# Decoder layer on one core: cross attention on 64x64 array tiles, self attention in groups of four heads, and a new order of the steps

### Which function is being tuned?

```python
x = x + self_attention(layernorm(x))          # 16 heads of 16, causal, Wq Wk Wv Wm with biases
x = x + cross_attention(ctx, layernorm(x))    # 4 heads of 64; latents = layernorm(x)
x = x + experts(layernorm(x))                 # 8 experts, top 2, capacity 768, 256 -> 1024 -> 256

# cross_attention(x=ctx, latents, mask)
xn = layernorm(x, ln_x_g, ln_x_b)
ln = layernorm(latents, ln_l_g, ln_l_b)
q = ln @ Wq.T
kv = concatenate([xn @ Wkv.T, ln @ Wlkv.T], axis=1)      # 1601 context keys, then 512 latent keys
k, v = kv[..., :256], kv[..., 256:]
attn = softmax(where(mask, rmsnorm(q, qn_g) * 64**-0.5 @ rmsnorm(k, kn_g).T, -max))
out = (attn @ v) @ Wo.T + bo
```

### Which lines change?

- Cross scores and cross sums both run as four products on 64x64 tiles of the array. The scores of one head are split by halves of the 128 keys. The sums are split by halves of the keys too and gather in two banks, which VectorE adds once for each pair of heads. The bank that held the self sums is gone; self sums now use the two general product banks.
- Where a step of self attention stands ahead of a cross step, the waits of the cross step are made ahead of the last product of the self step. Where none stands ahead, in a looped section, one matmul of a single column is put in.
- Self attention goes in four groups of four heads: ten maximum units, a transposition and a trip through DRAM for that group, ten score units, sums. The groups are spread over the 34 cross units.
- The parts of queries and keys lie in DRAM by feature of the head, with the 16 heads of a feature behind one another; the columns of Wq and Wk are reordered on VectorE before the loop, and their biases are loaded in 16 pieces each.
- Statistics, normalisation and transposition of the next context go in four pieces late in the cross units. The context's keys, and the statistics and normalisation of the next latents, move from the opening to the tail of the section before. Three of the value products move to the head of the opening.

```diff
--- before.py
+++ after.py
...
 
-    opening = [("l_stats", 0), ("c_k", 0), ("c_k", 1), ("l_norm", 0), ("x_base", 0), ("load", 0), ("l_T", 0), ("l_k", 0),
-             ("s_stats", 0), ("l_k", 1), ("l_sq", 0), ("s_norm", 0), ("l_q", 0), ("s_T", 0), ("s_q", 0), ("s_q", 1),
-             ("l_qss", 0), ("s_rest", 0), ("s_rest", 1), ("l_qn", 0)]
+    opening = [("c_v", 0), ("c_v", 1), ("c_v", 2), ("x_base", 0), ("load", 0), ("l_T", 0), ("l_k", 0), ("s_stats", 0),
+               ("l_k", 1), ("s_norm", 0), ("l_sq", 0), ("s_T", 0), ("s_q", 0), ("s_q", 1), ("l_q", 0), ("s_rest", 0),
+               ("s_rest", 1), ("l_qss", 0), ("l_v", 0), ("s_parts", 0), ("s_parts", 1), ("l_qn", 0)]
     for k in range(4):
-        opening += [("c_v", k), ("l_ss", k)]
-    opening += [("l_sq", 1), ("s_parts", 0), ("s_parts", 1), ("l_v", 0)]
-    for k in range(3):
-        opening += [("c_v", 4 + k), ("l_ss", 4 + k)]
-    opening += [("l_v", 1), ("l_ss", 7), ("l_qT", 0), ("s_v", 0)]
+        opening += [("c_v", 3 + k), ("l_ss", k)]
+    opening += [("l_sq", 1), ("l_v", 1), ("l_qT", 0), ("s_v", 0)]
+    opening += [("l_ss", 4 + k) for k in range(4)]
     for k, (name, i) in enumerate(opening):
         put(k - 100, name, i)
     for u in range(-AHEAD, NXU):
         if u + AHEAD < NXU:
             put(u, "x_scores", u + AHEAD)
-        if u >= 0:
-            put(u + 0.1, "x_sums", u)
-    for k, name in enumerate(("sc_stats", "sc_norm", "sc_T")):
-        put(CONTEXT_AT + CONTEXT_PACE * k, name)
-    for i in range(NSU):
-        put(MAX_AT + i * MAX_PACE, "s_max", i)
-    put(MAX_AT + NSU * MAX_PACE, "s_maxT")
-    scores_at = [SCORES_AT + i * SCORES_PACE if i < IN_CROSS else NXU + (i - IN_CROSS) * LATE_PACE for i in range(NSU)]
-    scores_at = [x + i // 10 * (SUMS_LAG + 0.2) for i, x in enumerate(scores_at)]
-    for i in range(NSU):
-        put(scores_at[i], "s_scores", i)
-    for k in range(H // HEADS_UP):
-        put(scores_at[10 * k + 9] + SUMS_LAG, "s_sums", k)
-        put(scores_at[10 * k + 9] + SUMS_LAG + HEAD_LAG, "s_head", k)
+        if 0 <= u < NXU - AHEAD:
+            put(u, "x_sums", u)
+    for k in range(NGROUP):
+        first = MAX_AT + k * GROUP_PACE
+        for i in range(GROUP):
+            put(first + i * GROUP_PACE / GROUP, "s_max", GROUP * k + i)
+        put(first + GROUP_PACE, "s_maxT", k)
+        first += GROUP_PACE + SCORES_LAG
+        pace = (GROUP_PACE - SUMS_LAG) / GROUP
+        for i in range(GROUP):
+            put(first + i * pace, "s_scores", GROUP * k + i)
+        put(first + (GROUP - 1) * pace + SUMS_LAG, "s_sums", k)
+        put(first + (GROUP - 1) * pace + SUMS_LAG + HEAD_LAG, "s_head", k)
+    units = [at_ for at_, name, _ in plan if name in ("s_max", "s_scores")]
+    for u in range(NXU - AHEAD, NXU):
+        put(min(at_ for at_ in units if at_ > u) + 0.001, "x_sums", u)
     for hp in range(XH // 2):
         put((hp + 1) * KT - 1 + HEAD_LAG, "x_head", hp)
-    for k, name in enumerate(("x_T", "x_out", "r_stats", "r_norm", "r_T", "r_logits", "r_best")):
-        put(NXU + 1 + TAIL_PACE * k, name)
-    put(PLACES_AT, "r_places")
-    for k, name in enumerate(("s_outT", "s_out")):
-        put(200 + k, name)
+    for name, at_ in TAIL:
+        put(at_, *name) if isinstance(name, tuple) else put(at_, name)
+    for k in range(PIECES):
+        put(CONTEXT_AT + k, "sc_stats", k)
+        put(CONTEXT_AT + PIECES + k, "sc_norm", k)
+        for ch in range(C):
+            put(CONTEXT_AT + PIECES + 0.5 + k + 0.2 * ch, "sc_T", ch * PIECES + k)
     order = sorted(plan, key=lambda x: x[0])
     return [(name, i) for _, name, i in order if ("s" if name[0] == "s" or name == "load" else "x") in STAGES[kind]]
 
 
-CONTEXT_AT, CONTEXT_PACE = 0.6, 1.5
-MAX_AT, MAX_PACE = 4.0, 0.42
-SCORES_AT, SCORES_PACE, SUMS_LAG = 23.5, 0.5, 0.8
-IN_CROSS, LATE_PACE = 20, 0.7
-HEAD_LAG, TAIL_PACE, PLACES_AT = 1.3, 2.2, 51.0
-
-PRODUCTS = {"l_T": C, "sc_T": C * -(-CT // 4), "l_q": T // 2, "s_T": C, "s_q": C, "s_v": T // 2, "l_qT": C,
+CONTEXT_AT = 25.3
+MAX_AT, GROUP_PACE, SCORES_LAG, SUMS_LAG, HEAD_LAG = 2.3, 6.5, 3.0, 0.8, 1.3
+TAIL = [("x_T", 35.0), ("x_out", 36.5), ("r_stats", 38.0), ("r_norm", 39.5), (("sc_k", 0), 39.6), ("s_outT", 41.0),
+        ("s_out", 42.0), ("sl_stats", 42.1), ("r_T", 42.5), ("r_logits", 43.0), ("sl_norm", 43.5), (("sc_k", 1), 44.0),
+        ("r_best", 45.0), ("r_places", 46.0)]
+
+PRODUCTS = {"l_T": C, "sc_T": 1, "l_q": T // 2, "s_T": C, "s_q": C, "s_v": T // 2, "l_qT": C,
             "s_max": 1, "s_maxT": 1, "x_T": C, "s_head": 1, "x_head": 2, "x_out": T // 2, "r_T": C, "r_logits": 1,
-            ("l_ss", 0): 1, ("l_ss", 4): 1, "r_places": 1, "s_outT": C, "s_out": T // 2}
-SCORES = {"x_scores": 2, "s_scores": 1, "c_k": -(-SCP // 512), "c_v": 1, "l_k": 1, "l_v": 1}
+            "s_sums": 1, ("l_ss", 0): 1, ("l_ss", 4): 1, "r_places": 1, "s_outT": C, "s_out": T // 2}
+SCORES = {"x_scores": 2, "s_scores": 1, "sc_k": -(-SCP // 512), "c_v": 1, "l_k": 1, "l_v": 1}
 PIECES = 4
+PART = -(-CT // PIECES)
+
+COL_TILES, ROW_TILES = 2, 2
+OFF_PE = ("load", "x_base", "s_stats", "s_norm", "s_rest", "s_parts", "sc_stats", "sc_norm",
+          "sl_stats", "sl_norm", "l_sq", "l_qss", "l_qn", "r_stats", "r_norm", "r_best")
+PRODUCT_SIGNALS = {**PRODUCTS, "s_sums": HEADS_UP}
+SCORE_SIGNALS = {**SCORES, "x_scores": 2 * COL_TILES}
 
 
...
             "resid": dram("resid", (B, S, D), F32),
-            "parts": dram("parts", (2, 3, D, S), BF16),
+            "parts": dram("parts", (2, 3, P, C, S), BF16),
             "maxima": dram("maxima", (H * T, P), BF16),
         }
...
         G = lambda i: psum[:, i % NG, :]
-        O = {"s": psum[:, NG, :], "x": psum[:, NG + 1, :]}
-        SX = lambda i: psum[:, NG + 2 + i % NS, :]
+        SUMS = [psum[:, NG + r, :] for r in range(ROW_TILES)]
+        SX = lambda i: psum[:, NG + ROW_TILES + i % NS, :]
...
         for n in ("Wq", "Wk", "Wv", "Wm"):
-            LOADS.append((w_self[n][:], a["L0_attn_" + n].rearrange("(c p) n -> p c n", p=P)))
+            dst = by_head[n] if n in by_head else w_self[n][:]
+            LOADS.append((dst, a["L0_attn_" + n].rearrange("(c p) n -> p c n", p=P)))
         for n in ("bq", "bk"):
-            LOADS.append((b_self[n][:], a["L0_attn_" + n].rearrange("(c p) -> p c", p=P)))
+            v = a["L0_attn_" + n].rearrange("(h c d) -> d h c", c=C, d=HS)
+            for d in range(HS):
+                LOADS.append((b_self[n][d * (H // C):(d + 1) * (H // C), :], v[d]))
         for n, src in (("bv", "L0_attn_bv"), ("bm", "L0_attn_bm"), ("bo", "L0_xattn_bo")):
             LOADS.append((spread[n][:], a[src].partition_broadcast(P)))
...
                                     sp.wait_ge(rested.sem, rested.of(sec.s, 2 + qk_ + 1))
-                                sp.dma_start(scratch["parts"][qk_, j, :, :].rearrange("(c p) s -> p c s", p=P),
-                                             part[qk_][:, j, :, :]).then_inc(stored.sem, 16)
+                                sp.dma_start(scratch["parts"][qk_, j, :, :, :], part[qk_][:, j, :, :]
+                                             ).then_inc(stored.sem, 16)
                         sp.wait_ge(stored.sem, stored.of(sec.s, 6 * 16))
                         for qk_, order in enumerate((Q_PARTS, K_PARTS)):
                             for j, p in enumerate(order):
                                 sp.dma_start(stack[qk_][j * HS:(j + 1) * HS, :, :],
-                                             scratch["parts"][qk_, p, :, :].rearrange("(h d) s -> d h s", d=HS)
+                                             scratch["parts"][qk_, p, :, :, :]
+                                             .rearrange("(d h) c s -> d (h c) s", d=HS)
                                              ).then_inc(stacked.sem, 16)
                     elif name == "s_maxT":
                         sp.wait_ge(g_taken.sem, g_taken.at(sec, TOOK[sec.kind][name, i]))
-                        sp.dma_start(scratch["maxima"], nmaxT[:]).then_inc(max_out.sem, 16)
-                        sp.wait_ge(max_out.sem, max_out.of(sec.s, 16))
-                        sp.dma_start(stack[0][MAXROW:MAXROW + 1, :, :], scratch["maxima"]
-                                     .rearrange("(a h t) p -> a h (t p)", a=1, h=H)).then_inc(max_in.sem, 16)
+                        h0 = i * HEADS_UP
+                        mine = scratch["maxima"][h0 * T:(h0 + HEADS_UP) * T, :]
+                        sp.dma_start(mine, nmaxT[:]).then_inc(max_out.sem, 16)
+                        sp.wait_ge(max_out.sem, max_out.of(sec.s, 16 * (i + 1)))
+                        sp.dma_start(stack[0][MAXROW:MAXROW + 1, h0:h0 + HEADS_UP, :],
+                                     mine.rearrange("(a h t) p -> a h (t p)", a=1, h=HEADS_UP)).then_inc(max_in.sem, 16)
                     elif name == "r_stats":
                         sp.wait_ge(g_taken.sem, g_taken.at(sec, TOOK[sec.kind]["x_out", 0]))
```

(193 more changed lines are left out.)

56 lines of the change are left out of this document (30 added, 26 removed).

### Where does the old version spend its time?

How to read it: one execution, slowest core, us unless ns; L and a number is a source line. 1 busy time by engine, 2 the same in 40 slices (tenths; PEclk the granted TensorE clock), 3 DMA queues, 4 the chain that set the end, 5 groups by cost and what they waited for, 6 DMA issues and landing times. The chain is left out here.

```text
span 2335.0 us, 30153 instructions
## 1 busy us (share of the span) xinstructions
PE 1990.7 (85%) x10098; PEld 1115.6 (48%) x10098; DVE 1125.5 (48%) x2344; ACT 778.3 (33%) x1210; POOL 382.2 (16%) x387
## 2 busy tenths in 40 slices
PE   3679998999899899989998999899899489999910
PEld 2246335534553563356335534553562357767710
DVE  6615854684467448545854684466435301001012
ACT  0033352345244424523352345235336031231200
POOL 1004002300330032024002300330130100000056
PEclk9589998999899999989998999899999689999965
DMA  7405101500150034005101600150000033214035
GB/s 226 44 1 99 14 1 58 82 1 10 58 73 2 17 80 44 1 29 98 15 1 58 82 1 10 53 67 2 13 4 1 13 104 131 86 44 148 13 114 169
DMA packets 112388, 120.82 MB, mean 52 GB/s; under 512 B 9584, under 2 KB 106577, under 8 KB 112248
## 3 DMA queue, kind: packets, MB, share of 16 engines
q1 hardware_dynamic: 87232, 86.87, 18.5%
q10 hardware_dynamic: 18880, 17.48, 2.3%
q0 software_dynamic: 6144, 14.67, 2.0%
HBM read 79.04 MB, written 42.07 MB: 52 GB/s over the span
## 5 line engine op out<-in xcount | busy, mean ns | idle before, releaser
L584 ACT ACTIVATE pr_x<-psum,key_bias,k_inv 128x512 f32<-128x512 f32 x416 | 299.4, 775 | 351.2 <-PE psum L790 340.1
L1058 DVE TENSOR_TENSOR xn_x<-xn_x,pr_x 128x1024 f32<-128x1024 f32 x240 | 292.9, 1220 | 70.2 <-ACT pr_x L584 67.7
L790 PE MATMUL psum<-qT,xk 64*128 64x512 f32 x1088 | 318.5, 654 | 3.0 <-ACT pr_x L584 1.9
L801 PE MATMUL psum<-pr_x,xv 128*64 128x512 f32 x1088 | 298.3, 628 | 0.0
L935 DVE TENSOR_REDUCE nmax<-psum 128x1 f32<-128x512 f32 (+3 forms) x512 | 221.5, 485 | 71.8 <-PE psum L670 70.0
L568 ACT ACTIVATE pr_s<-psum 128x512 f32<-128x512 f32 x320 | 171.3, 608 | 195.2 <-PE psum L677 195.1
L1302 DVE TENSOR_TENSOR oe<-psum,b 128x512 f32<-128x512 f32 x24 | 16.6, 692 | 314.2 <-PE psum L1277 314.2
L1265 PE MATMUL psum<-xeT,w 128*128 128x384 f32 x512 | 167.2, 489 | 0.0
L1277 PE MATMUL psum<-w,hT 128*128 128x256 f32 x768 | 166.4, 379 | 0.0
L669 PE MATMUL psum<-k_stack,q_stack 96*128 96x512 bf16 (+3 forms) x512 | 137.4, 329 | 29.4 <-DMA k_stack<-parts 13.1
L461 POOL TENSOR_TENSOR inv_r<-var_r,minus_half 128x4 f32<-128x4 f32 x8 | 8.1, 1007 | 916.9 <-DVE var_r L911 916.9
(11 more groups left out here) (210 smaller groups left out, 2721.5 us busy)
## 6 DMA issues: line engine op xcount, KB each, us to landing
w<-in_L_ffn_w SPq DMA_DIRECT2D x16, 1024.0 KB, 6.7
parts<-pr_s SPq DMA_DIRECT2D x48, 256.0 KB, 2.1
q_stack<-parts SPq DMA_DIRECT2D x48, 256.0 KB, 9.0
k_stack<-parts SPq DMA_DIRECT2D x48, 256.0 KB, 19.3
cb<-in_ctx SPq DMA_DIRECT2D x8, 1152.0 KB
expert_in<-xn_x ACTq DMA_DIRECT2D x12, 512.0 KB, 9.2
xe<-expert_in SPq DMA_DIRECT2D x8, 768.0 KB, 6.4
expert_out<-oe ACTq DMA_DIRECT2D x8, 768.0 KB, 3.7
```

The lines of the kernel that those rows point to most:

```text
L584: nc.scalar.activation(pr_x[:, (2 * i + hh) % NPX, :], SX(k - 2 + hh), ACT.Exp, bias=bias, scale=k_inv[:, j * XH + h:j * XH + h + 1]).then ...
L790: mm(dst, xk[lo:lo + XD, hp, j * P:(j + 1) * P], qT[lo:lo + XD, hp, :], start=True, stop=True, tile_position=(lo, 0)).then_inc(s_ready.sem, 1)
L801: mm(O["x"][lo:lo + XD, :], xv[:, j, 2 * hp + hh, :], pr_x[:, (2 * i + hh) % NPX, :], start=j == 0, stop=j == KT - 1, tile_position=(0, lo ...
L1058: V.tensor_tensor(added, both_heads(i - 1) if j == 1 else added, both_heads(i), ALU.add).then_inc(tiles_added.sem, 1)
```

### How fast was the old version?

| what | value |
|---|---|
| time, median of 3 runs | 2339.88 us (2331.84 to 2341.96) |
| the profiled execution's own time | 2336.78 us |
| its span in the profile | 2335.0 us |
| TensorE matmul busy | 1990.7 us (85%) |
| VectorE busy | 1125.5 us (48%) |
| ScalarE busy | 778.3 us (33%) |
| GpSimd busy | 382.2 us (16%) |
| mean granted TensorE clock | 0.915 of full speed |

### What happened to the run time?

Run time went up by 4.6%.

The kernel after takes 2444.73 us (2441.45 to 2445.01) against 2337.66 us: a ratio of 1.0457 (95% interval 1.043 to 1.0483), 107 us slower. The span is 2442.8 us, its mean granted clock 0.884.

What follows compares the result with a forecast made beforehand. TensorE was taken to bound the attention stage. Gains of 55 us (cross units) and 53 us (section turns), less about 10 us for setup, one-column matmuls and signals, made 98 us, rounded to 2240 us, between 2160 and 2315.

Steps and rivals of the forecast that it cites:

- the pace of the cross units: Cross score and sum products: one tiling for both, and waits made earlier, save 0.2 us in each of 272 units, 55 us.
- two fifths of the excess: Cross units: share given back of the 0.53 us between 2.27 us a unit and 1.74 us for the same work.
- the turn of the section: Between sections: idle TensorE and low clock cost 15 us in each of seven turns; half comes back, 53 us.
- The way to the other side: Maxima and self sums: 40 maximum units each wait 0.5 us more in seven sections, 140 us lost, 2380 us; slower 0.10.
- Setup: Before the loop: 32 small bias loads and reordered weights, counted with one-column matmuls and extra signals, cost about 10 us.

### Why was the prediction wrong?

The forecast was 2240 us; the kernel took 2444.73 us, where the one before took 2337.66.

- **What made it slower.** Two latencies lost their cover, the work that TensorE had while they ran. At the turn of a section, from its routing to the next section's first cross units, TensorE stood idle for some 12 us before the transposition of the next x (79.3 us in eight sections, 5.9 before). Before the first maxima it waited for the landing of the stack of keys (69.9 us, 13.1 before: 32.2 in the first section and some 5 in each looped one). With the base of the residual moved ahead of GpSimd's scatters, so that the next load starts earlier, the kernel took 2390 us; with the maxima begun at cross unit 6.3 and packed closer, 2404 us; with both, 2345 us. That is 99.6 of the 107 us: 72.2 us less idle time, and 29.4 us less busy time at a mean clock of 0.911 in place of 0.884.

- **Right: the pace of the cross units, in part by luck.** The forecast gave 55 us for one tiling in place of two. With the old tiles put back into the new kernel it took 2493 us, so the tiles gave 49 us. The starts agree: a unit of scores and sums takes 2.07 us with two tilings and 1.88 us with one. The Trainium skill, "TensorEngine Tiling (Array Packing)", section "Key Properties", says that changing the tiling mode drains TensorE. These starts fit that, but no run tells the drain from the smaller tiles. The working was off. The forecast's 2.27 us a unit came from busy time, which counts more than the pace from start to start, 2.07 us, and its share of two fifths of the excess had no source. The waits made earlier, which it counted too, gave nothing that shows: the new kernel with the old tiles has the unit of before, 2.07 us.

- **Wrong: the turn of the section.** The forecast added up idle time and low clock in a few windows, 15 us a section, and expected half of it back because work was moved "into gaps". In place of a gain of 7.5 us, a looped section got 19.8 us more idle TensorE (17.3 to 37.1), and its clock fell from 0.95 to 0.90. The failed step is the half expected back: it asked how much work moves into gaps, and not what work each latency has above it after the move. The chain of choices, scatters, base, load, normalisation and transposition was in the trace of before, with 11.35 us of context keys running under it. The change moved the keys to the tail, where 20 units of self scores had covered the chain of the routing, and those scores went among the cross units, where TensorE was busy anyway. With the keys put back into the opening the kernel took 2453 us, since the gap only went from the next x (79.3 to 25.0 us) to the routing (4.2 to 40.0 us) and the self attention's output (15.6 us).

- **Wrong: the landing of the stacks.** The forecast put this at nothing. In the looped section read above, the first maxima came 20.0 us after the first cross scores in the kernel before, and the change asks for them after 10.4 us: it starts them at cross unit 2.3 in place of 4.0, and it takes the transposition of the next context (7.6 us with its wait) out of that stretch. In the first section the context's place alone makes much of the wait: with both gaps closed it is 32.3 us, and 14.6 us once the context is begun early again (the wait for the context there rises from 8.3 to 20.2 us). Storing the parts by feature of the head cut the packets of that queue from 87232 to 58592, and a load of keys still took 19.7 us (median) to land, 19.3 before.

- **The way to the other side had another cause.** The forecast's slow case, 2380 us, was VectorE and shared banks making the maxima wait. TensorE's waits for VectorE's maxima fell from 19.0 to 11.4 us, and those of the maximum units alone from 11.7 to 1.0. That the kernel came out slower, as in that case, does not bear it out.

- **Setup cost nothing that shows.** A guess of 10 us stood against it; the first cross sums start at 227 us, 229 before.

- **The clock.** TensorE was busy for 4.19 of 12 us in the window where the hole at the turn begins, and the next 12 us ran at a granted clock of 0.50, which is the lower level, 1.2 of 2.4 GHz. The products with Wq behind the hole took 5.76 us, 3.69 before. So an idle microsecond can cost more than itself, but it need not over a whole execution: with this hole closed by the earlier base alone, idle time fell by 53.3 us and busy time stayed (1966.0 against 1965.4). The Trainium skill, "TensorE: Matmul & The Clock Gate", Part 1, puts the clock as throttled by default with activity releasing it. The two windows agree.

- **Open.** By estimate, 107 us lost in spite of the 49 us of the tiles means that the rest of the change cost some 156 us, and the two gaps account for about 100. With both closed, TensorE is busy for 54.7 us less than before (1936.0 against 1990.7) and idle for 60.9 us more (405.2 against 344.3), and the kernel stands 6.5 us above the one before. The waits that are still longer are those for the normalised context (60.4 us against 26.7), the first section's stacks (32.3 against 13.1) and the router's rows (19.7 against 0.8). Beginning the context earlier made its wait 75.4 us and the kernel 2360 us. The trace points to a third latency without cover: the context now goes in pieces, each asked for half a cross unit behind its normalisation, and TensorE waits for the context 29 times where it waited 8 times. No run separated these terms, and a cost of the shared banks and the groups that shows in no such wait is not excluded.

### What carries over to other kernels?

Before moving work out of a stretch, list the latencies that end there and the work that runs under each: work off the critical path by its own count may be the cover of a load, and moving it to a busy stretch makes a hole where it was. In an in-order queue, ask what stands ahead of the instruction that frees a buffer; here one move on GpSimd gave back 54 us. Judge a bundle part by part: here the tiling gained 49 us while two places of the new order lost about 100.

### Not expected of the hardware

A third fewer packets for the same 86.87 MB landed no sooner (19.7 us, 19.3 before). Products of 64x64 tiles, twice as many instructions for the same work, cost nothing extra: from the start of the scores to the start of the sums it is 0.91 us with eight records and 1.06 us with four records of the larger tiles.
